# A gated cross-attention block: x1 turned in another bank, the FFN a step later, results shared with ScalarE and GpSimd

**Profile.** The page is one execution under the profiler, slowest core; times in us unless marked ns, Lnnn a source line. Parts: engine busy times, 40 slices in busy tenths (PEclk is TensorE's granted clock), DMA queues, the critical chain, the costliest instruction groups (busy, mean ns, idle before and its releaser), DMA issues.

```text
span 239.4 us, 7631 instructions
## 1 busy us (share of the span) xinstructions
PE 224.7 (94%) x2896; PEld 187.3 (78%) x2896; DVE 171.5 (72%) x449; ACT 91.4 (38%) x182; POOL 114.3 (48%) x252
## 2 busy tenths in 40 slices
PE   8988968999999999999999999999999999998593
PEld 8767856888888888888888888888887878876472
DVE  4668493559568866886688786775577888888484
ACT  3364450554444453444444435434433223222110
POOL 8784776535632554554535535222222443524533
PEclk9999997999999999999999999999999999999889
DMA  7789989995999788768894699969946751342511
GB/s 221 220 235 324 323 212 249 222 311 156 260 248 312 200 236 205 197 183 231 227 244 115 177 250 262 251 169 272 222 110 175 217 155 50 96 125 112 153 45 66
DMA packets 89060, 48.09 MB, mean 201 GB/s; under 512 B 71232, under 2 KB 84928, under 8 KB 89024
## 3 DMA queue, kind: packets, MB, share of 16 engines
q1 hardware_dynamic: 38528, 34.49, 49.6%
q10 hardware_dynamic: 50496, 13.11, 24.5%
HBM read 26.61 MB, written 20.97 MB: 199 GB/s over the span
## 4 chain that ended last, share of the span: by engine, by line
PE 81%; DMA 7%; DVE 5%; ACT 3%; issue 1%; ACTq 1%; SPq 0%; DVEq 0%
PE p_proj L940 26%; PE p_score L877 15%; PE p_value L911 13%; PE p_out L1023 7%; PE p_ffn L1041 5%; PE p_tr L975 4%; PE p_tx L1008 4%; PE p_tx L892 4%; DMA scratch_q<-nat 3%; DVE x_t L790 2%; DMA attn_in<-scratch_attn 2%; DMA q_z<-scratch_q 2%; ACT x_t L594 1%; PE p_proj L923 1%; DMA scratch_attn<-attn_t 1%
## 5 line engine op out<-in xcount | busy, mean ns | idle before, releaser
L608 ACT ACTIVATE probs_t<-p_tx,half_bias 128x256 f32<-128x256 f32 x64 | 27.0, 474 | 49.4 <-PE p_tx L892 49.4
L460 POOL TENSOR_SCALAR var<-mv 128x1 f32<-128x1 f32 x32 | 7.1, 223 | 75.0 <-DVE mv L815 75.0
L877 PE MATMUL p_score<-k_z,q_z 128*32 128x64 f32 x1024 | 37.0, 297 | 3.2 <-DMA q_z<-scratch_q 3.2
L568 ACT ACTIVATE nat<-p_proj,bias_col 128x512 f32<-128x512 f32 x48 | 33.6, 700 | 11.2 <-ACT nat L568 6.2
L911 PE MATMUL p_value<-v_z,probs_t 128*32 128x68 f32 x1024 | 36.5, 295 | 0.4 <-ACT probs_t L608 0.4
L1023 PE MATMUL p_out<-wo_t,attn_in 128*128 128x256 f32 x128 | 34.0, 389 | 2.4 <-DMA attn_in<-scratch_attn 2.4
L877 PEld LDWEIGHTS p_score<-k_z,q_z 128*32 128x32 f32 x1024 | 28.5, 143 | 8.7 <-DMA q_z<-scratch_q 3.5
L594 ACT ACTIVATE x_t<-p_tx 128x256 fp32r<-128x256 f32 x32 | 12.3, 384 | 55.9 <-PE p_tx L1008 55.9
L911 PEld LDWEIGHTS p_value<-v_z,probs_t 128*32 128x32 f32 x1024 | 30.4, 126 | 1.1 <-ACT probs_t L608 0.6
L940 PE MATMUL p_proj<-xc_t,wk_t 128*128 128x512 f32 x96 | 27.4, 425 | 2.0 <-DVE xc_t L733 2.0
L760 DVE SCALAR_TENSOR_TENSOR x_all<-p_ffn,gain,x_all 128x256 f32<-128x256 f32 x32 | 15.2, 476 | 19.6 <-PE p_ffn L1041 19.6
(11 more groups left out here) (123 smaller groups left out, 343.6 us busy)
## 6 DMA issues: line engine op xcount, KB each, us to landing
scratch_k<-nat ACTq DMA_DIRECT2D x16, 256.0 KB, 5.0
scratch_v<-nat ACTq DMA_DIRECT2D x16, 256.0 KB, 4.4
k_z<-scratch_k SPq DMA_DIRECT2D x64, 64.0 KB, 2.6
scratch_q<-nat ACTq DMA_DIRECT2D x16, 256.0 KB, 3.8
v_z<-scratch_v SPq DMA_DIRECT2D x32, 128.0 KB, 3.5
q_z<-scratch_q SPq DMA_DIRECT2D x16, 256.0 KB, 4.1
scratch_attn<-attn_t SPq DMA_DIRECT2D x8, 512.0 KB, 5.1
attn_in<-scratch_attn SPq DMA_DIRECT2D x16, 256.0 KB, 3.4
```

What stands on the lines that cost most here:

```text
L568: act.activation(to, src, ACT.Identity, bias=bias_col[:, c:c + 1]).then_inc(nat_ready, 1)
L608: act.activation(probs_t[:, e % 2, :, half, :], p_turn.rearrange("p (k i) -> p k i", i=HEADS), ACT.Exp, bias=half_bias[:, half:half + 1]). ...
L877: last = pe.matmul(cols[32 * sq:32 * sq + 32, s2, sl, :, :], q_z[:, g % 2, :, :, :].rearrange("p a i r -> p (a i) r")[:, :, r], k_z[:, g % ...
```

**Old kernel.**

| what | value |
|---|---|
| time, median of 3 | 241.59 us (241.37 to 241.97) |
| profiled execution | 241.11 us, its span 239.4 us |
| busy: TensorE matmuls | 224.7 us (94%) |
| busy: VectorE | 171.5 us (72%) |
| busy: GpSimd | 114.3 us (48%) |
| busy: ScalarE | 91.4 us (38%) |
| TensorE busy from 115 to 155 us | 40.00 us |
| TensorE, VectorE busy from 205 to 215 us | 9.53, 8.82 us |
| TensorE busy from 225 to 239.4 us | 9.43 us |

**Reference program.**

```python
def block(x, ctx):
    h = layernorm(x)
    q, k, v = h @ wq + bq, ctx @ wk + bk, ctx @ wv + bv
    a = softmax(q @ k.T / 4) @ v          # for each tile and head
    x = x + tanh(g_xattn) * (a @ wo + bo)
    scale = max(mean(abs(wf)), 1e-5)
    w = clip(round(wf / scale), -1, 1) * scale
    return x + tanh(g_ffn) * (layernorm(x) @ w.T)
```

**Patch.** Four things change. From tile 16 on, x1 is transposed into the first bank of the projections. The FFN product and all behind it come a step later (lag 22 for 21), which makes the program a step longer. The FFN's results of tiles 14 to 22, 24, 26 and 28 are scaled by ScalarE into a buffer and added to x1 by GpSimd; VectorE does the others, as it did all of them before. x is loaded two steps ahead of its use instead of three. GpSimd's bias for the output is added ahead of the gains in a step, and the gains have four places instead of two.

```diff
-LAG = dict(ln1=0, turn=1, project=5, score=13, value=14, out=20, x1t=21, ffn=21)
+LAG = dict(ln1=0, turn=1, project=5, score=13, value=14, out=20, x1t=21, ffn=22)
-AHEAD = 3
+AHEAD = 2
+FREE = 16
+SHARED = (*range(14, 23), 24, 26, 28)
...
+        y_part = xn[:, 0:2, :]
+        def x1t_bank(o):
+            return p_tx[:, 256:512] if o < FREE else p_proj[0][:, 0:256]
+        def wait_y(engine, f):
+            if f in SHARED:
+                engine.wait_ge(y_added, SHARED.index(f) + 1)
+            else:
+                engine.wait_ge(y_ready, f + 1 - sum(1 for n in SHARED if n < f))
+        def wait_products(engine, f):
+            if f in SHARED:
+                engine.wait_ge(y_scaled, SHARED.index(f) + 1)
+            else:
+                wait_y(engine, f)
...
             def store(f):
-                sp.wait_ge(y_ready, f + 1)
+                wait_y(sp, f)
...
+            def add_y(f):
+                i = SHARED.index(f)
+                pool.wait_ge(y_scaled, i + 1)
+                nc.gpsimd.tensor_tensor(x_all[:, f % SLOTS, :], x_all[:, f % SLOTS, :], y_part[:, i % 2, :], ALU.add
+                                        ).then_inc(y_added, 1)
...
+            def scale_y(f):
+                i = SHARED.index(f)
+                act.wait_ge(ffn_done, f + 1)
+                act.wait_ge(gain2_done, f + 1)
+                if i >= 2:
+                    act.wait_ge(y_added, i - 1)
+                act.activation(y_part[:, i % 2, :], p_ffn[:, 0:D], ACT.Copy, scale=gain2[:, f % 4:f % 4 + 1]
+                               ).then_inc(y_scaled, 1)
             def step(s):                              # ScalarE
+                f = at(s - 1, "ffn")
+                if f in SHARED:
+                    scale_y(f)
...
             def step(s):                              # VectorE
                 f = at(s - 1, "ffn")
-                if f is not None:
+                if f is not None and f not in SHARED:
...
             def turn_probs(s, e):
                 if begun(s, "x1t") > 0:
-                    pe.wait_ge(x1_lo, begun(s, "x1t"))
+                    pe.wait_ge(x1_lo, min(begun(s, "x1t"), FREE))
...
             def step(s):                              # TensorE, stage x1t
-                    if begun(s - 1, "score") > 0:
+                    if o < FREE:
                         pe.wait_ge(exp_done, 2 * begun(s - 1, "score"))
+                    elif o == FREE:
+                        pe.wait_ge(nat_ready, 6 * NG - 1)
...
                 if f is not None:                     # TensorE, stage ffn
                     pe.wait_ge(x1_lo, f + 1)
                     if f >= 1:
-                        pe.wait_ge(y_ready, f)
+                        wait_products(pe, f - 1)
```

More of the change, by code:

```diff
@@ L92, in gated_block @@
         rstd2 = sb("rstd2", [P, 2])
-        gain2 = sb("gain2", [P, 2])
+        gain2 = sb("gain2", [P, 4])
         neg_half = sb("neg_half", [P, 4])
@@ L117, in gated_block @@
         p_ffn = ps("p_ffn")
-        p_turn, p_x1t = p_tx[:, 0:256], p_tx[:, 256:512]
+        p_turn = p_tx[:, 0:256]
         p_abs = p_score[:, 256:257]
@@ L190, in gated_block @@
         y_ready = sem("y_ready")
+        y_scaled = sem("y_scaled")
+        y_added = sem("y_added")
         weights = [wk, wv, wq, wo, wf]
@@ L387, in _ @@
             load_c(12)
-            load_x(15)
             load_c(13)
@@ L465, in gains2 @@
                     pool.wait_ge(setup_chain, 4)
-                if o >= 2:
-                    pool.wait_ge(y_ready, o - 1)
+                if o >= 4:
+                    wait_y(pool, o - 4)
                 pool.wait_ge(rstd2_done, o + 1)
-                nc.gpsimd.tensor_tensor(gain2[:, i:i + 1], rstd2[:, i:i + 1], scal[:, 4:5], ALU.mult
+                nc.gpsimd.tensor_tensor(gain2[:, o % 4:o % 4 + 1], rstd2[:, i:i + 1], scal[:, 4:5], ALU.mult
                                         ).then_inc(gain2_done, 1)
+            def add_y(f):
[3 more added lines that the diff above has]
+                                        ).then_inc(y_added, 1)
             def add_bias(o):
@@ L483, in step @@
                     normal1(t)
+                f = at(s - 1, "ffn")
+                if f in SHARED:
+                    add_y(f)
+                o = s + 5 - LAG["out"]
+                if 0 <= o < NT:
+                    add_bias(o)
                 o = at(s, "out")
@@ L486, in step @@
                     gains2(o)
-                o = s + 5 - LAG["out"]
-                if 0 <= o < NT:
-                    add_bias(o)
                 if FIRST <= s < FIRST + 2:
@@ L593, in step @@
                         act.wait_ge(ffn_done, o - 1)
-                    act.activation(x1_t[:, o % 2, 0, :], p_x1t, ACT.Copy).then_inc(x1_hi, 1)
+                    act.activation(x1_t[:, o % 2, 0, :], x1t_bank(o), ACT.Copy).then_inc(x1_hi, 1)
                 t = at(s, "turn")
@@ L760, in step @@
                     dve.scalar_tensor_tensor(out=x_all[:, f % SLOTS, :], in0=p_ffn[:, 0:D],
-                                             scalar=gain2[:, f % 2:f % 2 + 1],
+                                             scalar=gain2[:, f % 4:f % 4 + 1],
                                              in1=x_all[:, f % SLOTS, :], op0=ALU.mult, op1=ALU.add).then_inc(y_ready, 1)
@@ L789, in step @@
                     dve.wait_ge(x1_hi, o + 1)
-                    dve.tensor_tensor(x1_t[:, o % 2, 1, :], p_x1t, x1_t[:, o % 2, 0, :].bitcast(F32),
+                    dve.tensor_tensor(x1_t[:, o % 2, 1, :], x1t_bank(o), x1_t[:, o % 2, 0, :].bitcast(F32),
                                       ALU.subtract).then_inc(x1_lo, 1)
@@ L1004, in step @@
                         pe.wait_ge(x1_lo, o)
-                    if begun(s - 1, "score") > 0:
+                    if o < FREE:
                         pe.wait_ge(exp_done, 2 * begun(s - 1, "score"))
+                    elif o == FREE:
+                        pe.wait_ge(nat_ready, 6 * NG - 1)
                     for kc in range(KC):
-                        last = pe.transpose(p_x1t[:, kc * L:(kc + 1) * L], x_all[:, o % SLOTS, kc * P:kc * P + P], ident[:, :])
+                        last = pe.transpose(x1t_bank(o)[:, kc * L:(kc + 1) * L], x_all[:, o % SLOTS, kc * P:kc * P + P], ident[:, :])
                     last.then_inc(x1_turned, 1)
```

**After the run.** Change in run time: +1.8%.

The changed kernel takes 245.0 us (median of 4, 242.74 to 246.3), beside 241.48 us for the kernel before (240.17 to 241.97, 4 runs). The ratio is 1.0175, 95% interval 1.0118 to 1.0232: slower. Ratios here, also those of the experiments, are taken from comparable runs only and can differ a little from the quotient of two medians.

What follows compares the result with a forecast made beforehand. The prediction took TensorE's own work to bound steps 21 to 36, with waits to save only in steps 37 to 44. Sum: 241.6 - 2.4 + 0.9 = 240.1 us, range 239.0 to 241.2.

Steps and rivals of the forecast that it cites:

- The shorter steps: Steps 37 to 44, after the projections: x1's own bank saves 0.34 us a step, 2.7 us in eight, counted as 2.4.
- The transfer of the last group's attention then starts that much earlier: After steps 37 to 44: the last group's attention starts its transfer earlier by the 2.4 us counted there.
- The end: Behind the last group's attention transfer: one more FFN round of product and result, less overlap with the split, about 0.9 us.
- The other side that I named: x comes late for VectorE's statistics, holding the scores' maxima 0.3 us in ten steps: 243 us; slower given 0.10.

**Why the prediction was wrong.**

I predicted 240.1 us (239.0 to 241.2), faster; it became 245.0 us, 1.75% slower. The main cause is a new wait: TensorE comes to the output projection of tile 20 before the attention of tiles 20 to 23 is back from DRAM, since the shorter steps used up the 0.9 us by which it had been early, and the trip through DRAM took 2.9 us longer. TensorE stands idle for 2.9 us there and loses 0.9 us more in that step and the next, largely at half the clock: 3.8 us, more than the 2.8 us that the shorter steps gave. With the write of that one group's attention issued ahead of the other transfers of its step, and nothing else moved, the wait at tile 20 shrank to 0.3 us, the eight steps behind the projections (37 to 44) took 32.07 us instead of 35.47, and the kernel took 239.22 us, ratio 0.9864 to the kernel before.

- **The shorter steps (right in size, in part by luck).** I said that a bank of its own for x1 saves 0.34 us a step in eight steps. Undisturbed steps went from 4.31 to 3.96 us, and VectorE kept up. But with the bank alone, without the later FFN, they took 4.07 us: the bank gives 0.24 us, and the other 0.11 us come from the later FFN, which I had counted as a cost only.
- **"The transfer of the last group's attention then starts that much earlier" (the step that failed).** I took the 2.4 us saved on TensorE as time saved in the program, asked of the transfers only when the last one starts, and put a wait for the one before it at nothing. The group before it goes the same way through DRAM, and three steps lie between its values and its use. Before, the attention was ready at 185.03 us, TensorE used it at 196.36, and it was back by about 195.5 (the second read issued at about 191.98, landing 3.5 us later at most): 0.9 us to spare. Three steps shorter by 0.35 us use up about as much, so the spare time was gone before anything else changed.
- **What made it a wait of 2.9 us.** The trip from the attention's being ready to its being back took 13.3 us instead of 10.5: the write went out 2.43 us after the attention was ready (1.95 before), the reads could start 6.28 us after that (4.57), and the way back took about 0.7 us more. 0.9 us less time to the use, and 0.5, 1.7 and 0.7 us more on the way, make the 0.9 us to spare a wait of 2.9. In SyncE's queue the write stood behind the store of a result that now waits for GpSimd, and behind the reads of v and q. With only that store moved behind the write, it went out 0.86 us earlier, the wait was 1.0 us and the kernel took 240.49 us (ratio 1.0055); with no result shared at all, the wait was still 2.2 us and the kernel no faster (ratio 1.022). So the wait does not need the sharing. How it divides between the store, the reads and the slower transfers is not shown: each of these kernels has one trace.
- **The end (right in kind, too small).** I charged 0.9 us for a further round of product and result behind the last tile. It measured 1.14 us (4.14 instead of 3.00 us from the last output projection to the last product), and with the FFN's lag put back alone it was 3.00 us again, the kernel at 244.02 us. Another 1.2 us of the end I had not counted: TensorE stayed at 1.2 GHz for two tiles after the last wait instead of one. The trace of the write put ahead, with the same lag, has the full clock there and takes 5.75 us from the projection of tile 28 to that of tile 31 instead of 8.06, so it belongs to the clock in these executions and not to the lag.
- **The other side that I named (x arrives late) was not it.** VectorE did wait twice for x, 2.4 us in all, but TensorE has no wait from it, the stretch to step 36 is 0.3 us longer at most, and the kernel with the write ahead, which loads x as late, is faster than the kernel before.

With the write ahead and the FFN's lag back at 21 the kernel took 238.34 us, ratio 0.9888, which cannot be told from the write ahead alone. What stays open: why a write behind the reads landed in 5.6 to 6.4 us in all five traces with shorter steps and in 4.6 us before, and why the bank alone gained nothing by its median (241.93 us, ratio 1.0036) though its trace shows a wait of 0.25 us only. The five traces are one each of five different programs, and their waits at tile 20 run from 0.25 to 2.9 us; how much of that is chance is not shown.

**What to carry to other kernels.**

Before a busy engine gets shorter steps, list every transfer that has to be back a fixed number of steps later, with its spare time. The trip does not get shorter with the steps: here it took 10.5 us before the change and 11.0 to 13.3 us in the five traces with shorter steps and the write behind the reads, and 0.9 us of spare time were gone after three steps that were 0.35 us shorter each. Look at what such a transfer stands behind in its queue: one write moved ahead in SyncE's order was worth 3.4 us here. A stage put a step later fills waits in the middle (0.11 us a step here), but its rounds come one by one at the end (1.1 us), so count both.

**What the runs showed of the hardware.**

- A 512 KB write issued by SyncE right after reads of v and q (512 KB each) took 4.6 to 6.4 us from issue to landing in six traces, and 2.8 and 3.4 us in the two where it was issued ahead of them. The Trainium skill, page "DMA: Bandwidth & Descriptors", section "Queues, rings and completion order", says that each DMA engine consumes the descriptors of one queue in ring order. The traces agree in kind: first in the queue, the write was done in about half the time. Whether the order or the load on the DMA engines did that, no run here separates.
- Between 192 and 194 us only 14 GB/s moved, and yet the write counted as landed only at 193.98. What held up the last of it stays open.
- A wait of 2.9 us was followed by TensorE at 1.2 GHz (0.50 from 200 to 202 us), but one of 2.3 us in the kernel with the write ahead was followed by the full clock. In one and the same execution, that of the kernel without sharing, a wait of 2.2 us was followed by a lower clock (0.57 from 196 to 200 us) and a later one of 2.5 us was not (1.00 from 224 to 231 us). The Trainium skill, page "TensorE: Matmul & The Clock Gate", section "HAM oscillation — how this bites in real kernels", tells of waits for transfers after which TensorE is throttled again. The traces here agree in kind, and show that the length of the wait alone does not tell whether it happens.
